# A two-chunk product in three TensorE passes: the low parts of two chunks as two 64-row tiles side by side

## The chip, the cores and the metric

The kernel runs on one core of one Trainium2 chip. The metric is the device time of one execution in microseconds, and the median of several runs is compared. A core has five engines that run their own queues in order: TensorE (matrix products; PE in the profile, its weight loads PEld), VectorE (DVE), ScalarE (ACT), GpSimd (POOL) and SyncE (SP, which issues most transfers). They meet at semaphores. Products of TensorE land in PSUM, in banks of 512 columns, and VectorE or ScalarE read them from there.

## What is computed

A small language-model tower over 32 sequences of 512 tokens: hashed embedding rows are projected to 256 channels, then comes a mixing block with gates and a running state, then a mixture of experts. The change is in the experts' first product. Cut from the reference:

```python
spikes_enc = jax.nn.sigmoid(inputs_embeds @ enc_W + enc_b)
cont = flat @ s2c_W + s2c_b                                   # n x 64
h = jax.nn.relu(jnp.einsum('nm,emh->enh', cont, We1) + be1[:, None, :])
expert_out = jnp.einsum('enh,ehm->enm', h, We2) + be2[:, None, :]
output_flat = jnp.einsum('enm,ne->nm', expert_out, gates)
```

There are 8 experts with 256 hidden units each. All experts are computed for all tokens, and the gates weigh them.

## The kernel before

**Tiling.** The work goes by batch, one sequence of 512 tokens each, 32 in all. The 2048 hidden units of the experts are 16 chunks of 128. For a chunk, `x_exp` of TensorE (L1400 and below) multiplies the weights `we1` (128 rows x 128 columns of the chunk) with `cont` of the batch (512 columns) into the PSUM bank `Y[ch % 2]`; `x_exp` of VectorE (L1147 to L1155) takes it out with bias, relu and gate into `hid[:, ch % 4]`; `x_sec` of TensorE (L1412 and below) multiplies two chunks of `hid` with `we2`.

**High and low parts.** A pass in the type float32r takes rounded numbers. To keep precision, both factors are split into a rounded high part and a rest, the low part. `cont` has 64 channels, so the 128 rows hold it twice: `conth` is the high part, `contl` the low part, both in rows 0 to 63 and again in 64 to 127. `we1` has its high part in rows 0 to 63 and its low part in rows 64 to 127; `late_experts` of VectorE (L861 to L867) makes them once, early in the run. So the pass with `conth` (L1409) gives high x high and low x high in one, and the pass with `contl` (L1410) gives the high x low product, and low x low on top:

```python
w = we1[:, ch * P:(ch + 1) * P]
mm(Y[ch % 2][:], w, conth[:], start=True, stop=False)
mm(Y[ch % 2][:], w, contl[:], start=False, stop=True).then_inc(w1_t.sem, 1)
```

Each `mm` issues a load of its weights and a pass. Two chunks take four passes.

**What waits for what.** VectorE's `x_exp` of chunk `ch` waits for `w1_t` (the chunk's second pass), for the gates `gb`, and from chunk 4 on for `w2_t` (that `hid[:, ch % 4]` has been read). TensorE's `x_exp` of chunk `ch` from 2 on waits for `hid_ok` at `ch - 1`, so until VectorE has emptied the bank with chunk `ch - 2`. `x_sec` of pair j waits for both `hid` of its pair.

**The order of the work.** Each engine runs a list of parts written out by hand: `FILL` for the first steps, `ORDER` for the 28 steps from 2 to 29, `DRAIN` for the end. A step mixes parts of different batches; letters say how far ahead a part's batch is (`x_` is one behind the step, `c_` one ahead). TensorE's list for a step begins

```python
"x_exp0 x_exp1 t_y0 x_exp2 x_exp3 c_us0 x_sec0 x_sec1 t_y1 x_exp4 x_exp5 c_us1 x_exp6 x_exp7 c_int0 "
"c_head0 c_head1 x_sec2 x_exp8 x_exp9 c_us2 c_head2 x_sec3 x_exp10 x_exp11 c_us3 c_head3 c_head4 "
```

and further on has `x_exp12 x_exp13 c_int3`, `c_head24` to `c_head31`, `h_eT t_xnT x_exp14 x_exp15 h_proj0`. VectorE's list for a step begins `x_exp0 x_exp1 l_st x_exp2 x_exp3 c_u0 l_norm c_u1 c_p0 x_exp4 x_exp5 x_exp6 c_u2 c_u3 x_exp7 c_p1 x_exp8 x_exp9`. Pair k below means chunks 2k and 2k + 1.

**Shapes on the array.** A product of 128 rows and 128 columns uses the whole array (128\*128 in the profile: rows of the weights, columns of the weights). Other parts use a piece of it: `c_us` (L1315, L1321) four tiles of 64\*64, `c_int` (L1330), `c_head` (L1340) and `x_sec` (L1417, L1421) tiles of 64 columns, `f_logit` (L1392) one of 64 rows, 64\*128. `t_y` (L1357), `h_proj` and `h_q` (through the helper at L273 to L275) use the whole array. Products in plain f32 run as two passes each, of twice the time per column.

Of the kernel before, what the change touches and what calls it, by code (L numbers as in the profile page):

```python
# [20 lines left out]
F32 = mybir.dt.float32  # L21
# [4 lines left out]
ALU = mybir.AluOpType  # L26

P = 128
# [6 lines left out]
H, M, E, HE = 512, 64, 8, 256  # L35
# [31 lines left out]
def tower(nc, A, out):  # L67
    with ExitStack() as ctx:
        def sb(name, shape, dt=F32):
            return ctx.enter_context(nc.sbuf_tensor(name, shape, dt))  # L70

        def sem(name):
            return ctx.enter_context(nc.semaphore(name))

        def per(name, n):
            return PerBatch(sem(name), n)
# [7 lines left out]
        we1raw = W[:, :, :].rearrange("p a b -> p (a b)")  # L84
        rw1raw = gb[:, 6, 0:M]
# [41 lines left out]
        rw1 = sb("rw1", [2 * M, M], F32R)  # L127
# [3 lines left out]
        we1 = sb("we1", [2 * M, E * HE], F32R)  # L131
# [65 lines left out]
        conth = sb("conth", [2 * M, S], F32R)  # L197
        contl = sb("contl", [2 * M, S], F32R)
# [22 lines left out]
        Y = [ctx.enter_context(nc.psum_tensor(f"Y{i}", [P, 512], F32)) for i in range(3)]  # L221
# [7 lines left out]
        late = sem("late")  # L229
# [31 lines left out]
        w1_t, hid_ok, w2_t, o_t, oT_ok = per("w1_t", 16), per("hid_ok", 16), per("w2_t", 16), per("o_t", 1), per("oT_ok", 2)  # L261
# [182 lines left out]

        NLOADS = 27
        LOADED = 16 * NLOADS
        FOLDED, CONSTS, LATE1 = 9, 9, 4
        LATE = 18
        block = ctx.enter_context(nc.Block())

        @block.sync
# [208 lines left out]
        def _(act):  # L660
# [129 lines left out]
            def w_late(b, u, half):  # L790
                act.wait_ge(late, LATE)

# [4 lines left out]
        def _(dve):  # L797
# [46 lines left out]
            for r in range(2):  # L844
                rows = slice(r * L, (r + 1) * L)
# [15 lines left out]
            def late_experts(b, u, half):  # L861
                dve.wait_ge(loaded, LOADED)
                for dst, src in ((we1, we1raw), (rw1, rw1raw)):
                    dve.tensor_copy(dst[:], src).then_inc(late, 1)
                dve.wait_ge(late, 2)
                for dst, src in ((we1, we1raw), (rw1, rw1raw)):
                    dve.tensor_tensor(dst[M:2 * M], src[M:2 * M], dst[M:2 * M].bitcast(F32), ALU.subtract).then_inc(late, 1)  # L867

            def late_rest(b, u, half):
                dve.tensor_scalar(encb[:], encb[:], 0.5, None, ALU.mult).then_inc(late, 1)  # L870
# [11 lines left out]
                dve.tensor_tensor(biasout[:], Y[2][0:E, 0:M], be2[:], ALU.add).then_inc(late, 1)  # L882
                dve.wait_ge(late, LATE - 2)
                for dst, src, high in ((encwl, encwr, encwh), (c2swl, c2swr, c2swh)):
                    dve.tensor_tensor(dst[:], src, high[:].bitcast(F32), ALU.subtract).then_inc(late, 1)
                dve.wait_ge(late, LATE)

# [309 lines left out]
            def w_loaded(b, u, half):  # L1197
                dve.wait_ge(loaded, LOADED)

            parts.update({"w_loaded": w_loaded, "late_experts": late_experts, "late_rest": late_rest})  # L1200
            run_all("dve", parts)

        @block.tensor
        def _(pe):
            mm = pe.matmul
# [9 lines left out]
            for j in range(2):  # L1215
                for t in range(2):
                    ins = mm(Y[j][:, 0:half_w], projc[:, t, :], wall[:, t, j * half_w:(j + 1) * half_w],
                             start=t == 0, stop=t == 1)
# [182 lines left out]
            def x_exp(b, u, half, ch):  # L1401

                if ch == 0:
                    pe.wait_ge(cont_ok.sem, cont_ok.at(b, 2))
                    pe.wait_ge(z_ok.sem, z_ok.at(b, 0))
                if ch >= 2:
                    pe.wait_ge(hid_ok.sem, hid_ok.at(b, ch - 1))
                w = we1[:, ch * P:(ch + 1) * P]
                mm(Y[ch % 2][:], w, conth[:], start=True, stop=False)  # L1409
                mm(Y[ch % 2][:], w, contl[:], start=False, stop=True).then_inc(w1_t.sem, 1)  # L1410

            def x_sec(b, u, half, j):  # L1412

# [18 lines left out]
            def x_dec(b, u, half, j):  # L1432
                pe.wait_ge(c2s_ok.sem, c2s_ok.at(b, 4))
                for c in range(2):
                    for k in range(4):
# [5 lines left out]
                               "h_ex": h_ex, "c_us": c_us, "c_int": c_int, "c_head": c_head, "c_hoT": c_hoT,  # L1441
                               "t_y": t_y, "t_xnT": t_xnT, "f_enc": f_enc, "f_s2c": f_s2c, "f_route": f_route, "f_logit": f_logit,
                               "f_gT": f_gT, "x_exp": x_exp, "x_sec": x_sec, "x_c2s": x_c2s,
                               "x_dec": x_dec}
            def w_late(b, u, half):
                pe.wait_ge(late, LATE)

# [53 lines left out]
```

## Time and profile before

| | us |
|---|---|
| median of 3 runs (lowest, highest) | 2129.37 (2128.61, 2130.55) |
| the profiled execution | 2124.78 |
| its span, first to last instruction | 2122.6 |
| TensorE, VectorE busy in it | 2031.1, 1673.3 |
| mean granted TensorE clock | 0.983 |

The profile was taken from one more execution. Its span is 2.2 us shorter than its own time, and its time 4.6 us shorter than the median of the runs. In the views below, times are in us from the first instruction unless ns stands there; a pass on TensorE is pipelined, so that its duration is longer than the distance to the next one, and that distance is what a pass costs in a row of passes. xN is a count of instructions, which a timeline merges where they follow each other with the same line. A bracket at the end of a row is the idle time of that engine just before it and what ended it.

### The profile page before, as it was taken

The numbers are of one execution on the slowest core, as the hardware profiler recorded it, in microseconds if no ns is written. First come the engines' busy times: TensorE is split into PE (matmuls) and PEld (weight loads), VectorE is DVE, ScalarE is ACT, GpSimd is POOL, SyncE is SP. The second block draws the span as 40 slices with busy tenths as digits, with TensorE's granted clock in tenths as the row PEclk, the third lists the DMA queues.
The fourth block names the chain that finished last, engine by engine and source line by source line (L and its number), as shares of the span: only waits on it lengthen the run. The fifth ranks groups of instructions, "written<-read, shape, count | busy, mean of one in ns | idle before, by whom it ended". The sixth has DMA issues, their size and how long they took to land.

```text
span 2122.6 us, 41936 instructions
## 1 busy us (share of the span) xinstructions
PE 2031.1 (96%) x14243; PEld 1361.7 (64%) x14243; DVE 1673.3 (79%) x4723; ACT 960.8 (45%) x2561; POOL 1056.4 (50%) x1166
## 2 busy tenths in 40 slices
PE   5789999999999999999999999999999999999996
PEld 3457666566666666766666666666666666676553
DVE  5567888888888888888888888888888888888754
ACT  2534445454444445444544444444544454454321
POOL 5553545644545654454564444565445456544412
PEclk8799999999999999999999999999999999999998
DMA  5121122222112222212222211222221222221111
GB/s 128 41 81 56 40 72 86 86 76 72 60 51 86 86 86 76 71 34 78 86 86 76 81 61 44 83 86 86 76 71 41 71 86 86 76 86 49 33 60 60
DMA packets 78276, 151.29 MB, mean 71 GB/s; under 512 B 11624, under 2 KB 62576, under 8 KB 73840
## 3 DMA queue, kind: packets, MB, share of 16 engines
q1 hardware_dynamic: 73968, 140.22, 21.2%
q0 software_dynamic: 4096, 8.40, 1.6%
q8 instruction: 114, 1.87, 0.4%
q14 instruction: 98, 0.80, 0.1%
HBM read 122.38 MB, written 26.21 MB: 70 GB/s over the span
## 4 chain that ended last, share of the span: by engine, by line
PE 74%; POOL 8%; issue 6%; DVE 4%; ACT 4%; DMA 4%; SPq 0%; POOLq 0%; DVEq 0%; ACTq 0%
PE Y L1437 10%; PE Y L1421 8%; PE X L273 6%; PE X L275 6%; PE X L274 6%; PE X L1381 5%; PE Y L1409 5%; PE X L1340 4%; PE Y L1410 4%; PE X L1357 3%; ACT hid L775 3%; PE X L1330 3%; POOL W L616 2%; POOL cbd L629 2%; DMA W<-gd 2%
## 5 line engine op out<-in xcount | busy, mean ns | idle before, releaser
L1154 DVE SCALAR_TENSOR_TENSOR hid<-Y,be1n,gb 128x512 f32<-128x512 f32 x512 | 368.5, 747 | 69.3 <-PE Y L1410 62.3
L732 ACT ACTIVATE W<-W,acol 128x64 f32<-128x64 f32 x1024 | 255.0, 334 | 259.4 <-POOL W L616 259.3
L582 POOL TENSOR_TENSOR rs<-vareps,mhalf 128x4 f32<-128x4 f32 x32 | 32.3, 1008 | 594.7 <-DVE vareps L912 594.7
L1421 PE MATMUL Y<-hid,we 128*64 128x512 f32 x1024 | 268.8, 612 | 1.5 <-DVE hid L1154 1.5
L1437 PE MATMUL Y<-decw,hid 128*128 128x256 f32 x1024 | 237.3, 385 | 4.8 <-ACT hid L775 1.5
L1409 PE MATMUL Y<-conth,we 128*128 128x512 f32 x512 | 233.8, 457 | 5.0 <-DVE hid L1154 3.2
L1437 PEld LDWEIGHTS Y<-decw,hid 128*128 128x128 f32 x1024 | 189.5, 190 | 37.3 <-ACT hid L775 13.4
L1410 PE MATMUL Y<-contl,we 128*128 128x512 f32 x512 | 202.3, 395 | 0.0
L629 POOL TENSOR_TENSOR cbd<-cst,blockmask 128x264 f32<-128x264 f32 x224 | 192.4, 881 | 4.9 <-DVE cst L1005 4.4
L1340 PEld LDWEIGHTS X<-vh,W 128*64 128x64 f32 x4096 | 147.2, 139 | 47.6 <-issue 26.0
L616 POOL TENSOR_TENSOR W<-W,future 128x512 f32<-128x512 f32 x128 | 163.7, 1288 | 16.7 <-DMA W<-gd 16.6
L897 DVE COPY kg<-X 128x400 f32<-128x400 f32 x128 | 73.1, 571 | 120.9 <-PE X L275 120.9
L739 ACT ACTIVATE num<-X 128x264 f32<-128x264 f32 x128 | 49.4, 386 | 258.8 <-PE X L1340 257.6
L573 POOL DMA_INDIRECT e<-in_emb,idxs x128 | 135.2, 1057 | 59.4 <-issue 31.1
L1409 PEld LDWEIGHTS Y<-conth,we 128*128 128x128 f32 x512 | 96.6, 189 | 95.0 <-issue 44.8
L1340 PE MATMUL X<-vh,W 128*64 128x33 f32 x4096 | 152.7, 223 | 0.0
L756 ACT ACTIVATE sp<-X,encb 128x512 f32<-128x512 f32 x128 | 88.4, 691 | 139.2 <-PE X L275 139.2
L595 POOL TENSOR_SCALAR vh<-v,rs,rsr 128x256 f32<-128x256 f32 x256 | 141.9, 566 | 7.2 <-POOL rsr L590 7.2
L1357 PE MATMUL X<-woutT,hoT 128*128 128x256 f32 x512 | 125.8, 389 | 1.0 <-DVE hoT L1059 1.0
L1357 PEld LDWEIGHTS X<-woutT,hoT 128*128 128x128 f32 x512 | 95.7, 192 | 38.3 <-issue 23.9
L675 ACT ACTIVATE hh<-X 128x256 f32<-128x256 f32 x128 | 49.1, 383 | 152.7 <-PE X L275 152.3
L1381 PE MATMUL X<-sp,s2cwh 128*128 128x512 f32 x256 | 115.2, 593 | 0.0
(239 smaller groups left out, 4593.4 us busy)
## 6 DMA issues: line engine op xcount, KB each, us to landing
gb<-gs SPq DMA_DIRECT2D x32, 2048.0 KB, 7.2
W<-gd SPq DMA_DIRECT2D x128, 256.0 KB, 3.8
out<-z SPq DMA_DIRECT2D x32, 512.0 KB, 2.9
gdec<-dec SPq DMA_DIRECT2D x32, 256.0 KB, 3.2
decT<-gdec SPq DMA_DIRECT2D x32, 256.0 KB, 4.2
e<-in_emb,idxs POOLq DMA_INDIRECT x128, 2.7
W<-in_we SPq DMA_DIRECT2D x2, 512.0 KB
gb<-in_wall SPq DMA_DIRECT2D x1, 784.0 KB
```

The costliest lines, as they stand in the source:

```text
L595: pool.tensor_scalar(vh[:, r, c, :, 0:DV], v[:, c, :].rearrange("p (h d) -> p h d", d=DV), rs[:, u, c:c + 1], rsr[:, r, c:c + 1], ALU.mult ...
L616: pool.tensor_tensor(r, r, bc1(future[:], (P, NH, L)), ALU.add).then_inc(masked.sem, 1)
L629: pool.tensor_tensor(cbd[:, slot(s)].rearrange("p (g n) -> p g n", n=HW), bc1(cst[:, s - 1], (P, 2, HW)), blockmask[:].rearrange("p h d -> ...
L732: ins = act.activation(W[:, c, h * L:(h + 1) * L], W[:, c, h * L:(h + 1) * L], ACT.Exp, bias=acol[:, c, h:h + 1], scale=-1.0)
L1154: dve.scalar_tensor_tensor(out=hid[:, ch % 4, :], in0=Y[ch % 2][:], scalar=be1n[:, ch:ch + 1], in1=gb[:, ch // 2, :], op0=ALU.max, op1=ALU ...
L1340: ins = mm(X[2][r * L:(r + 1) * L, h * DV1:(h + 1) * DV1], W[:, c, h * L:(h + 1) * L], vh[:, r, c, h, :], start=False, stop=h == NH - 1)
L1357: ins = mm(X[3 + j][:, c * D:(c + 1) * D], hoT[:, k, (2 * j + c) * P:(2 * j + c + 1) * P], woutT[:, k, :], start=k == 0, stop=k == 1)
L1381: ins = mm(X[3][:], s2cwh[:, k, :], sp[:, k, :], start=k == 0, stop=k == 3)
L1409: mm(Y[ch % 2][:], w, conth[:], start=True, stop=False)
L1410: mm(Y[ch % 2][:], w, contl[:], start=False, stop=True).then_inc(w1_t.sem, 1)
L1421: mm(Y[2][x:x + M, :], we2[:, ch, :], hid[:, ch % 4, :], start=ch == 1, stop=j == NCH // 2 - 1).then_inc(w2_t.sem, 1)
L1437: ins = mm(Y[j][:, c * D:(c + 1) * D], hid[:, k, t:t + P], decw[:, k, :], start=k == 0, stop=k == 3)
```

## The change

In a pair of chunks, each chunk has its high x `conth` pass as before, and behind the odd chunk's come two passes of 64 rows: rows 0 to 63 of the even chunk's weights with rows 0 to 63 of `contl` into `Y[0]`, and rows 64 to 127 of the odd chunk's weights with rows 64 to 127 of `contl` into `Y[1]`. So that both halves are high parts, the odd chunks of `we1` have high and low exchanged: the low part is now in rows 0 to 63. `late_experts` does this with two subtractions of 64 rows, each over the 8 chunks of one parity (a pattern with strides), in place of one over all 16; `rw1` is as before. The counts of `late` rise by one. The low x low product falls away. `w1_t` is raised for both chunks by the two 64-row passes. Order tables, waits of `x_exp`, VectorE's `x_exp` and everything else are unchanged.

```diff
-        FOLDED, CONSTS, LATE1 = 9, 9, 4
-        LATE = 18
+        FOLDED, CONSTS, LATE1 = 9, 9, 5
+        LATE = 19
...
                 dve.wait_ge(late, 2)
-                for dst, src in ((we1, we1raw), (rw1, rw1raw)):
-                    dve.tensor_tensor(dst[M:2 * M], src[M:2 * M], dst[M:2 * M].bitcast(F32), ALU.subtract).then_inc(late, 1)
+                for r in range(2):
+                    rows = slice((1 - r) * M, (2 - r) * M)
+                    raw, high = (t.rearrange("p (n r k) -> p r n k", r=2, k=P)[rows, r] for t in (we1raw, we1[:, :]))
+                    dve.tensor_tensor(high, raw, high.bitcast(F32), ALU.subtract).then_inc(late, 1)
+                dve.tensor_tensor(rw1[M:2 * M], rw1raw[M:2 * M], rw1[M:2 * M].bitcast(F32), ALU.subtract).then_inc(late, 1)
...
                 if ch >= 2:
                     pe.wait_ge(hid_ok.sem, hid_ok.at(b, ch - 1))
-                w = we1[:, ch * P:(ch + 1) * P]
-                mm(Y[ch % 2][:], w, conth[:], start=True, stop=False)
-                mm(Y[ch % 2][:], w, contl[:], start=False, stop=True).then_inc(w1_t.sem, 1)
+                mm(Y[ch % 2][:], we1[:, ch * P:(ch + 1) * P], conth[:], start=True, stop=False)
+                if ch % 2:
+                    for k in range(2):
+                        rows = slice(k * M, (k + 1) * M)
+                        w = slice((ch - 1 + k) * P, (ch + k) * P)
+                        mm(Y[k][:], we1[rows, w], contl[rows], start=False, stop=True).then_inc(w1_t.sem, 1)
```

## Rows read from the trace of the kernel before

**Rows 1.** The page, busy time of each engine.
```profile
PE 2031.1 (96%) x14243; PEld 1361.7 (64%) x14243; DVE 1673.3 (79%) x4723; ACT 960.8 (45%) x2561; POOL 1056.4 (50%) x1166
```

**Rows 2.** Busy time by stretch, one steady step; after POOL the granted TensorE clock.
```profile
962.20:1024.40 62.20, 61.99 (x445) 42.15 (x444) 51.42 (x147) 29.97 (x82) 33.02 (x37) 1.00 0.24 74
```

**Rows 3.** The page, the chain that ended last, by engine.
```profile
PE 74%; POOL 8%; issue 6%; DVE 4%; ACT 4%; DMA 4%; SPq 0%; POOLq 0%; DVEq 0%; ACTq 0%
```

**Rows 4.** The page, costliest groups: busy us, mean ns of one, idle before.
```profile
L1154 DVE SCALAR_TENSOR_TENSOR hid<-Y,be1n,gb 128x512 f32<-128x512 f32 x512 | 368.5, 747 | 69.3 <-PE Y L1410 62.3
...
L1410 PE MATMUL Y<-contl,we 128*128 128x512 f32 x512 | 202.3, 395 | 0.0
```

**Rows 5.** Timeline of TensorE's passes in one step: start us, us, engine, line.
```profile
1032.81 0.39 PE L1410 MATMUL Y<-contl,we 128*128 128x512 f32 x1
...
1033.27 0.40 PE L1410 MATMUL Y<-contl,we 128*128 128x512 f32 x1
...
1033.87 0.61 PE L1321 MATMUL X<-qbd,kT 64*64 64x256 f32 x8
1034.41 0.50 PE L1409 MATMUL Y<-conth,we 128*128 128x512 f32 x1
1034.75 0.39 PE L1410 MATMUL Y<-contl,we 128*128 128x512 f32 x1
1034.98 0.40 PE L1409 MATMUL Y<-conth,we 128*128 128x512 f32 x1
1035.22 0.40 PE L1410 MATMUL Y<-contl,we 128*128 128x512 f32 x1
...
1037.31 0.50 PE L1409 MATMUL Y<-conth,we 128*128 128x512 f32 x1
...
1040.39 0.50 PE L1409 MATMUL Y<-conth,we 128*128 128x512 f32 x1
```

**Rows 6.** Timeline of TensorE's weight loads in the same step.
```profile
1033.59 0.21 PEld L1315 LDWEIGHTS X<-wv,kg 64*64 64x64 f32 x8 [0.37 <-issue]
...
1034.75 0.19 PEld L1409 LDWEIGHTS Y<-conth,we 128*128 128x128 f32 x1
```

**Rows 7.** Timeline of VectorE in the same step.
```profile
1024.05 1.41 DVE L1154 SCALAR_TENSOR_TENSOR hid<-Y,be1n,gb 128x512 f32<-128x512 f32 x2 [1.03 <-PE Y L1410]
...
1033.24 1.41 DVE L1154 SCALAR_TENSOR_TENSOR hid<-Y,be1n,gb 128x512 f32<-128x512 f32 x2
1035.18 0.75 DVE L1154 SCALAR_TENSOR_TENSOR hid<-Y,be1n,gb 128x512 f32<-128x512 f32 x1 [0.53 <-PE Y L1410]
...
1036.59 0.74 DVE L1154 SCALAR_TENSOR_TENSOR hid<-Y,be1n,gb 128x512 f32<-128x512 f32 x1
```

**Rows 8.** Timeline of weight loads where 64 rows end and the whole array follows.
```profile
1007.54 0.30 PEld L1392 LDWEIGHTS X<-rw,r1T 64*128 64x128 f32 x2
1007.86 0.19 PEld L273 LDWEIGHTS X<-eTh,wfh 128*128 128x128 f32 x1
```

**Rows 9.** Groups of TensorE by shape, the 64\*64 product of `c_us`.
```profile
L1321 PE MATMUL X<-qbd,kT 64*64 64x256 f32 x1024 | 87.9, 386 | 0.0
```

**Rows 10.** Timelines of VectorE and TensorE where `c_head24` waits for `W`.
```profile
1048.80 0.69 DVE L993 TENSOR_TENSOR W<-X,W 128x512 f32<-128x512 f32 x1 [0.75 <-ACT W L732]
...
1049.55 1.12 PE L1340 MATMUL X<-vh,W 128*64 128x33 f32 x32
```

**Rows 11.** Timelines of VectorE and TensorE: `hid` of pair 6 and pair 7.
```profile
1050.70 1.41 DVE L1154 SCALAR_TENSOR_TENSOR hid<-Y,be1n,gb 128x512 f32<-128x512 f32 x2
...
1052.43 0.39 PE L1409 MATMUL Y<-conth,we 128*128 128x512 f32 x1
```

**Rows 12.** Timeline of TensorE in the last batch, two pairs that follow each other.
```profile
2084.47 0.50 PE L1409 MATMUL Y<-conth,we 128*128 128x512 f32 x1
...
2086.61 0.50 PE L1409 MATMUL Y<-conth,we 128*128 128x512 f32 x1
```

**Rows 13.** The instruction of `late_experts` at L867: duration in ns, start us.
```profile
L867 DVE TENSOR_TENSOR we<-W,we x1: 2289/2289/2289, 44.1 to 44.1; 64x2048 fp32r<-64x2048 f32 x1
```

## The prediction

> **What bounds the kernel now.** I read the page first: TensorE is busy for 2031.1 us, 96% of the span [rows 1]. Then I cut out one steady step (the order table runs 28 times): of 62.20 us TensorE is busy for 61.99 at a granted clock of 1.00, VectorE for 51.42 [rows 2]. The chain that ended last is 74% TensorE and 4% VectorE [rows 3]. So in a step a saved or lost TensorE pass counts in full, and VectorE has some 11 us of air, though not at every point. The groups give the two sides of the product that is changed: TensorE's second pass of a chunk (L1410) lasts 0.395 us, and VectorE takes 0.747 for each `hid` (L1154), so 1.4 for a pair of chunks [rows 4]. The timelines of pairs 2 to 4 (chunks 4 to 9) of one step [rows 5 to 7] carry the rest.
>
> **TensorE's own work.** One whole-array pass starts 0.23 after the other (1034.75, 1034.98), its weights loaded behind the one before. The change takes a pass from each of 8 pairs in 32 batches: 256 x 0.23 = 59 us, if nothing else changed. But the shape changes, and the trace prices that. After the pass of 1033.27 the load of the 64\*64 shape starts at 1033.59, so 0.32 later and not beside it: 0.09 for emptying the array [rows 5, 6]. And the first pass in a new shape has its load in the open: 1034.41 to 1034.75 is 0.34, so 0.11 more than 0.23 [rows 5]. The trace has no step from 128\*128 to 64\*128, but it has the way back (L1392 to L273): loads that follow at 0.11 (two in 0.30 from 1007.54, so the last at 1007.65), then 0.21 to the load of the whole array [rows 8]. That is 0.10 again, so I take 0.09 each way; the ends are 0 (the shapes share a mode) and 0.10.
>
> Do the two tiles run side by side? Eight 64\*64 passes of 0.386 each lie within 0.61 at L1321 [rows 5, 9]; two of the four tiles lie above each other as the new ones do. I take full overlap; the other end is one after the other, 0.23 more a pair.
>
> A pair, from its first pass to the load of the next shape: before 3 x 0.23 + 0.32 = 1.01, after 0.23 + 0.32 + 0.11 + 0.23 + 0.09 = 0.98. Where another shape follows anyway the pair thus wins 0.03. Where the whole array follows, before it was 4 x 0.23 = 0.92 and after it is 0.98 + 0.11 = 1.09: it loses 0.17. By the order table, pairs 0 (`t_y`) and 7 (`h_proj`) lose, the six before `c_us` and `c_int` win: +0.34 - 0.18 = +0.16 us a step. The saved pass is spent on two changes of shape.
>
> **When the products arrive.** Before, VectorE could start on the even chunk 0.23 + 0.39 = 0.62 after the pair began, on the odd one at 1.09. Now both come at 0.23 + 0.32 + 0.50 = 1.05 (0.50 is the first pass in a new shape, 1034.41 [rows 5]). So the even one is 0.43 later, and the odd one waits behind it on VectorE. Behind pair 0 VectorE had idled 1.03 for it (1024.05 [rows 7]), so it starts 0.43 later; queued behind are `l_st`, on which POOL's `l_st` and then `l_norm` hang, the next pair, `c_u0`, `c_u1`, `c_p0`. They run without a gap up to pair 2, so all are 0.43 late.
>
> Who waits for that? Y is two banks: pass 1 of a pair needs the even `hid` of the pair before, pass 2 the odd one. A wake-up on TensorE costs 0.06 (W ends at 1049.49, L1340 starts at 1049.55 [rows 10]), on VectorE 0.04 (the pass of 1034.75 ends at 1035.14, `hid` starts at 1035.18). The walk through the step:
> - Pair 2 began at 1032.81 - 0.23 = 1032.58; TensorE is now 0.17 - 0.03 = 0.14 later, so 1032.72. Products at 1033.77, `hid` 1033.81 to 1035.22 (1.41 for two [rows 7]).
> - Pair 3: load due 1034.41 + 0.11 = 1034.52, but the even `hid` ends at 1034.55: 1034.61. Pass 2 would start at 1034.95; its load must wait until 1035.22 + 0.06 and takes 0.11: 1035.39, against 1034.98 before. **Stall 0.09 + 0.44.** The tiles load at 1035.71, TensorE leaves 0.60 late (1036.14 for 1035.54).
> - Its `hid` start at 1036.25 (before 1035.18); with `c_u2`, `c_u3` between, the odd one ends 1.07 later than before, 1038.40 for 1037.33. Pair 4 would load at 1037.31 + 0.60 = 1037.91 and start pass 2 at 1038.25; `hid` allows 1038.40 + 0.17 = 1038.57. **Stall 0.32.** TensorE is now 0.60 - 0.03 + 0.32 = 0.89 late.
> - Pairs 5 and 6 come 3 us and more after the pair before (1040.39 [rows 5]): -0.06. Pair 7: `hid` ends at 1052.11 [rows 11], so pass 2 at 1052.28 at best; it stood at 1052.43 and should come 0.23 earlier, at 1052.20: stall 0.08, and 0.17 for the whole array behind it.
>
> Sum of a step: 0.89 - 0.06 + 0.25 = **1.08 us, times 28 is 30**. Could an existing wait swallow it? `c_head24` and `c_int1` wait for ACT and POOL, but those chains start at `l_st` and are only 0.43 late where TensorE is 0.8: they get air, and give none back, as TensorE was 99.7% busy. The stall can be no less than nothing and hardly more than 1.5 a step (both waits of all three pairs).
>
> **Filling and draining.** In the last batch pairs of chunks follow at 2.14 (2084.47 to 2086.61 [rows 12]). Now pass 2 to pass 2 takes 0.32 + 0.50 + 0.04 + 1.41 + 0.17 = 2.44: 0.30 x 7 = 2 us. Batches 0, 29 and 30 have pairs at wider distances: I take 2 us for the three. `late_experts` splits one subtraction of 2.289 us over 64x2048 [rows 13] into two of half the size with strides: once, between 0 and 2.3 us (half the rate), nearest to the row 0.1. No DMA, POOL, SP or ACT instruction moves; the higher `late` counts change only which number is waited for.
>
> In all 30 + 4 = 34 us. The profiled execution took 2124.78, so 2159 for it; the median of the runs is 2129.37, 4.6 above, so **2163 us**.
>
> The Trainium skill speaks against the change too (TensorEngine Tiling (Array Packing), Performance Considerations, PSUM Bottleneck): tiling speeds up TensorE but not what empties PSUM, which may become the bottleneck. Here the trace agrees at pairs 2 to 4: 1.41 us of VectorE a pair beside 0.92 of passes. By that rule alone the saved passes of those pairs bring nothing, and the sum would be near the time of before.
>
> **Rivals.** A measurement of this kernel can tell about 0.2% (4.3 us) from no change.
> - *As worked out*: 0.72, own range 2150 to 2180.
> - *The stalls vanish* (VectorE catches up sooner than the rows let me see): only the shapes cost, 0.16 x 31 = 5 us: 2134. For it: VectorE idles 11 us a step; against: pair 3's second load was already held up (1034.75, just behind the `hid` that ends at 1034.65 [rows 6, 7]). 0.10.
> - *The other side: no emptying between whole array and 64-row tiles.* Then a pair takes 0.69, and the gain is up to 59 us: 2070. It decides only if VectorE keeps up: both products would come at 0.86, 0.24 late, pair 2's `hid` would end at 1034.89 and pair 3's pass 2 start at 1035.06, after 1034.98 as before: the 0.9 us won by then is gone, about 2131. For it: tiles can share the array's rows; against: rows 8. 0.10, half of it at 2131, half faster.
> - *The tiles run one after the other*: 59 us more, and each of two stalls 0.23 longer, 28 x 0.46 = 13: 34 + 72 = 106, 2235. For it: two tiles at one pass's full rate into the same columns of PSUM, which the 64\*64 rows (twice as long per column) don't show. 0.06.
> - *It doesn't do what it says*: the halves run as whole-array passes, four as before: 2129. 0.02.
>
> The Trainium skill (TensorE: Matmul & The Clock Gate, Part 3: Packing small matmuls) has tiles in different row groups run concurrently, four of 32 rows 3.07 times as fast. By that rule alone a pair is three passes, which is the 2070 of the third rival; that tiles overlap, rows 5 and 9 show too.
>
> **How the numbers follow.** Likeliest 2163. The range reaches down over the second and the half of the third rival to 2130, and up to 2184: 0.6 us a step more of stalls (17) and 2.3 for the strided subtraction, 2163 + 19, rounded. Left out are the 2070 and 2235 cases, the last rival and the tails of mine. Faster: 0.05 of the third rival. Same: 0.05 of it, 0.03 of the second at the edge, 0.02 of the last: 0.10. Slower: 0.72 + 0.07 + 0.06 = 0.85.
>
> **What would show it.** Two 64\*128 passes a pair at the same moment, their load 0.32 behind the whole-array pass; the load behind them 0.43 later; a step of 63.3 us; TensorE's loads at L1409 waiting for `hid` much more often, at pairs 3 and 4 by 0.3 to 0.5; VectorE's pairs of `hid` starting together. I am wrong if the tiles' load lies beside the pass ahead of it, if tiles follow each other, or if a step takes 62 us or less.

## The result, and the profile after

The changed kernel takes **2164.29 us** (median of 3 runs, 2164.02 to 2166.62) where the kernel before takes 2129.37: a ratio of 1.0165 [1.0148, 1.0183], so 35 us slower. The profiled executions stand further apart, 2166.62 and 2124.78 us, as that of before lies 4.6 below its median; their spans are 2164.8 and 2122.6.

The page after, busy time of TensorE and the groups of the two products and of `hid` (busy us, mean ns of one, idle before):
```profile
PE 2062.6 (95%) x14243; PEld 1325.4 (61%) x14243; DVE 1660.4 (77%) x4724; ACT 961.2 (44%) x2561; POOL 1057.5 (49%) x1166
...
L1157 DVE SCALAR_TENSOR_TENSOR hid<-Y,be1n,gb 128x512 f32<-128x512 f32 x512 | 368.1, 746 | 121.5 <-PE Y L1416 112.2
...
L1411 PE MATMUL Y<-conth,we 128*128 128x512 f32 x512 | 215.4, 475 | 15.6 <-DVE hid L1157 10.3
...
L1411 PEld LDWEIGHTS Y<-conth,we 128*128 128x128 f32 x512 | 89.5, 190 | 122.5 <-DVE hid L1157 106.3
...
L1416 PE MATMUL Y<-contl,we 64*128 64x512 f32 x512 | 128.9, 499 | 0.0
```
TensorE issues as many passes as before [rows 1], since two half tiles stand where two whole passes stood, and is 31.5 us longer at it. VectorE does the same 368 us of `hid`, but idles 121.5 ahead of it where it idled 69.3 [rows 4]; the loads of the first pass now wait 106.3 for `hid`, where it was 36.7. A steady step of after, for [rows 2]:
```profile
977.50:1040.80 63.30, 62.76 (x445) 40.64 (x443) 51.02 (x148) 29.97 (x80) 33.05 (x36) 1.00 0.24 75
```
The same clock and the same work in 63.30 us for 62.20. What the step loses is seen in the timeline of pairs 2 to 4 (all engines), which answers to [rows 5 to 7]:
```profile
1047.14 0.41 PEld L1411 LDWEIGHTS Y<-conth,we 128*128 128x128 f32 x2
...
1047.91 0.50 PE L1416 MATMUL Y<-contl,we 64*128 64x512 f32 x2
1048.42 0.46 PE L1318 MATMUL X<-wv,kg 64*64 64x132 f32 x8
1048.44 1.41 DVE L1157 SCALAR_TENSOR_TENSOR hid<-Y,be1n,gb 128x512 f32<-128x512 f32 x2
1049.25 0.19 PEld L1411 LDWEIGHTS Y<-conth,we 128*128 128x128 f32 x1 [0.39 <-DVE hid L1157]
...
1049.91 0.19 PEld L1411 LDWEIGHTS Y<-conth,we 128*128 128x128 f32 x1 [0.47 <-DVE hid L1157]
...
1050.34 0.49 PE L1416 MATMUL Y<-contl,we 64*128 64x512 f32 x2
...
1050.87 0.75 DVE L1157 SCALAR_TENSOR_TENSOR hid<-Y,be1n,gb 128x512 f32<-128x512 f32 x1 [1.01 <-PE Y L1416]
...
1052.28 0.75 DVE L1157 SCALAR_TENSOR_TENSOR hid<-Y,be1n,gb 128x512 f32<-128x512 f32 x1
1052.47 0.19 PEld L1411 LDWEIGHTS Y<-conth,we 128*128 128x128 f32 x1 [0.81 <-DVE hid L1157]
```
Two tiles take 0.50 us together, so they run side by side. VectorE starts on both products right behind them (1048.44) and not on the even one 0.43 earlier; pair 3's second load waits for that `hid` until 1049.91, 0.66 behind its first load, where 0.34 is the distance if nothing hinders it [rows 5].

Where do the 42.2 us between the two spans lie? The two kernels cut at the first pass of batches 1, 28, 29, 30 and 31 (columns as in [rows 2]), before and then after:
```profile
207.76:1900.40 1692.64, 1680.15 (x11963) 1134.42 (x11962) 1396.10 (x3942) 809.26 (x2161) 889.53 (x973) 1.00 0.24 73
1900.41:1963.23 62.82, 62.09 (x445) 41.84 (x444) 52.47 (x146) 30.00 (x81) 28.51 (x32) 1.00 0.21 64
1963.23:2024.50 61.27, 55.59 (x395) 35.48 (x393) 42.54 (x112) 21.24 (x57) 22.14 (x20) 0.97 0.22 72
2024.50:2074.65 50.15, 45.20 (x180) 26.36 (x180) 27.92 (x76) 9.20 (x16) 6.77 (x4) 1.00 0.14 53
2074.65:2122.60 47.95, 29.06 (x110) 15.10 (x110) 22.23 (x47) 5.17 (x8) 11.44 (x6) 0.86 0.07 23
```
```profile
210.88:1929.11 1718.23, 1699.57 (x11964) 1098.90 (x11963) 1385.23 (x3942) 809.37 (x2161) 890.36 (x973) 1.00 0.23 72
1929.11:1992.36 63.25, 62.74 (x446) 40.71 (x445) 51.34 (x146) 29.91 (x81) 28.43 (x32) 1.00 0.21 65
1992.36:2058.87 66.51, 59.47 (x395) 36.10 (x393) 41.38 (x112) 21.45 (x57) 22.14 (x20) 0.92 0.20 64
2058.87:2112.64 53.77, 47.11 (x180) 25.40 (x180) 27.82 (x76) 9.19 (x16) 6.77 (x4) 0.97 0.12 47
2112.64:2164.80 52.16, 31.65 (x110) 14.41 (x110) 22.28 (x47) 5.16 (x8) 11.45 (x6) 0.86 0.07 23
```
The 27 steady batches lose 25.6 us (0.95 each, 0.90 in the median). The four stretches from batch 28 to the end lose 13.5 (235.7 for 222.2), much more than the steady rate would give (3.8). The remaining 3.1 lie ahead of batch 1, 2.8 of them before the first expert pass, where only `late_experts` differs (two subtractions of 1.22 us for one of 2.289 [rows 13]); that first pass comes anywhere from 139.3 to 146.5 us in the kernels below, with the same code ahead of it, so this part cannot be told from chance.

### The profile page after: what moved, and what is told of

Same layout as the page of the kernel before. It is cut to its first block, busy times and chain, and to the rows that moved or that the text cites. A ratio compares the mean times of both kernels' runs of the same rounds, so it can differ in the third digit from the quotient of the medians.

```text
span 2164.8 us, 41937 instructions
## 1 busy us (share of the span) xinstructions
PE 2062.6 (95%) x14243; PEld 1325.4 (61%) x14243; DVE 1660.4 (77%) x4724; ACT 961.2 (44%) x2561; POOL 1057.5 (49%) x1166
## 4 chain that ended last, share of the span: by engine, by line
PE 74%; issue 6%; DVE 6%; POOL 6%; ACT 4%; DMA 3%; SPq 0%; POOLq 0%; DVEq 0%; ACTq 0%
PE Y L1443 10%; PE Y L1427 8%; PE X L273 6%; PE X L275 6%; PE X L274 6%; PE X L1384 5%; PE Y L1411 5%; PE X L1343 4%; PE Y L1416 4%; PE X L1360 4%; ACT hid L775 3%; DVE hid L1157 2%; PE X L1333 2%; POOL cbd L629 2%; POOL W L616 2%
## 5 line engine op out<-in xcount | busy, mean ns | idle before, releaser
L1157 DVE SCALAR_TENSOR_TENSOR hid<-Y,be1n,gb 128x512 f32<-128x512 f32 x512 | 368.1, 746 | 121.5 <-PE Y L1416 112.2
L1411 PE MATMUL Y<-conth,we 128*128 128x512 f32 x512 | 215.4, 475 | 15.6 <-DVE hid L1157 10.3
L629 POOL TENSOR_TENSOR cbd<-cst,blockmask 128x264 f32<-128x264 f32 x224 | 185.1, 851 | 10.8 <-DVE cst L1008 8.8
L616 POOL TENSOR_TENSOR W<-W,future 128x512 f32<-128x512 f32 x128 | 171.3, 1347 | 15.5 <-DMA W<-gd 15.3
L1411 PEld LDWEIGHTS Y<-conth,we 128*128 128x128 f32 x512 | 89.5, 190 | 122.5 <-DVE hid L1157 106.3
L1416 PE MATMUL Y<-contl,we 64*128 64x512 f32 x512 | 128.9, 499 | 0.0
L273 PE MATMUL X<-wfh,eTh 128*128 128x512 f32 (+1 forms) x256 | 111.5, 435 | 6.1 <-DVE eTl L893 2.9
```

Source lines behind the costliest of these rows:

```text
L273: mm(dst, wh, xh, start=start, stop=False)
L616: pool.tensor_tensor(r, r, bc1(future[:], (P, NH, L)), ALU.add).then_inc(masked.sem, 1)
L629: pool.tensor_tensor(cbd[:, slot(s)].rearrange("p (g n) -> p g n", n=HW), bc1(cst[:, s - 1], (P, 2, HW)), blockmask[:].rearrange("p h d -> ...
L1157: dve.scalar_tensor_tensor(out=hid[:, ch % 4, :], in0=Y[ch % 2][:], scalar=be1n[:, ch:ch + 1], in1=gb[:, ch // 2, :], op0=ALU.max, op1=ALU ...
L1411: mm(Y[ch % 2][:], we1[:, ch * P:(ch + 1) * P], conth[:], start=True, stop=False)
L1416: mm(Y[k][:], we1[rows, w], contl[rows], start=False, stop=True).then_inc(w1_t.sem, 1)
```

## The experiments

Step times below are the median distance from one batch's pair 0 to the next in the trace (62.64 before, 63.54 after); "the end" is from batch 28's pair 0 to the end of the span (222.2 and 235.7). Profiles are single executions; a time, a median of several runs.

**One part at a time: the wait, the shape, the saved pass.** First the lateness alone, the kernel before with VectorE's even product waiting for the odd chunk:
```diff
-                dve.wait_ge(w1_t.sem, w1_t.at(b, ch + 1))
+                dve.wait_ge(w1_t.sem, w1_t.at(b, ch + 2 - ch % 2))
```


> The kernel before with its four whole-array passes and their order; only VectorE's even chunk waits for the odd chunk's signal too. So the even product is used 0.47 us later (0.62 to 1.09 after the pair begins), and TensorE's work is the same. If the late even product is what costs (my theory): pair 3 is held up by 0.31 and pair 4 by 0.09 a step, 28 x 0.40 = 11 us, and about 4 in the last batches: about 2144 us. If lateness is free and only the change of shape costs: 2129.

Measured: 2142.56, ratio 1.0044 [1.0026, 1.0063]. The stalls come where they were expected (pair 3's second load is 0.41 later, which leaves `c_int0` 0.29 late; `c_us2` to `x_sec4` are 0.45 late), but the step is only 0.1 longer, 62.75: from `c_int1` on 0.3 of it is gone. The end costs 234.0, so 11.8 more: most of what the wait costs is there. The expected 2144 came about by another split, 11 us in the steps and 4 at the end.

Then the shape alone, the odd chunk's second pass on one tile of 64 rows (the low 64 rows of its low part left out):
```diff
-                mm(Y[ch % 2][:], w, contl[:], start=False, stop=True)
+                rows = slice(0, M if ch % 2 else P)
+                mm(Y[ch % 2][:], w[rows], contl[rows], start=False, stop=True)
```


> The kernel before, but the odd chunk's second pass is one tile of 64 rows (the odd chunk's low x low product is left out): no pass saved, the even product as early as before, two more changes of shape a pair. By my price of a change (0.09 for emptying, 0.11 for the load in the open): +0.20 for the six pairs with another shape behind them, +0.40 for the two with the whole array behind them, 2.0 us a step, 64 us in all: about 2193. If whole array and 64-row tiles need no emptying: at most the open loads, and near 2129.

Measured: 2175.5, ratio 1.0194 [1.0155, 1.0233]. The price of a change of shape is as worked out: TensorE is 0.40 later behind pair 0, where the whole array follows, and 0.19 to 0.20 later behind each pair that another shape follows. Up to `x_sec4` that makes 1.36; at `c_int1` it is 1.04, and the step ends 1.41 longer (64.05), not 2.0. The end costs 226.9, only 4.7 more.

Then the saved pass without the shape: the even chunk keeps one whole-array pass (its low part is left out), with the even product early, and the same with it late:
```diff
-                mm(Y[ch % 2][:], w, conth[:], start=True, stop=False)
-                mm(Y[ch % 2][:], w, contl[:], start=False, stop=True).then_inc(w1_t.sem, 1)
+                if ch % 2 == 0:
+                    mm(Y[0][:], w, conth[:], start=True, stop=True).then_inc(w1_t.sem, 1)
+                else:
+                    mm(Y[1][:], w, conth[:], start=True, stop=False)
+                    mm(Y[1][:], w, contl[:], start=False, stop=True).then_inc(w1_t.sem, 1)
```


> Three whole-array passes a pair, no tiles: the even chunk's low pass is left out, so the even product is ready after its first pass, 0.23 earlier than before. A pass saved, no change of shape, no lateness: 256 x 0.23 = 59 us, so about 2070 by every theory in which TensorE bounds the steps; if VectorE already bounds them, less is gained.

> As the three whole-array passes with the even low pass left out, but VectorE's even chunk waits for the odd chunk's signal, at 0.86 after the pair began in place of 0.62. By my walk of the third rival the 0.24 of lateness takes back all of the saved passes: about 2131. If lateness of 0.24 is free: 2070.

Measured: 2123.69 (ratio 0.9960 [0.9939, 0.9981]) and 2132.0 (1.0008 [0.9987, 1.0028]). The first is a plain miss: eight passes fewer in a step, 1.84 us, and the step is 62.28, 0.4 shorter. The second came out as expected but not for the reason given: its step is 62.42, so the lateness costs 0.1 there, and 9.2 us at the end (234.0 for 224.8). By their ratios the three parts (wait, shape, saved pass) are +9, +41 and -8 us, 42 together, which their intervals cannot tell from the 35 of the whole change. The waits of TensorE in the run with the even product early show what holds it (us in all, times, longest):
```profile
PE X L1330 <- POOL cbd L629: 15.7, 27, 3.2
PE X L1330 <- ACT num L739: 11.5, 30, 0.6
PE X L1315 <- DVE W L993: 9.2, 12, 2.6
```
In the kernel before the first line reads:
```profile
PE X L1330 <- POOL cbd L629: 3.8, 2, 2.1
```
And GpSimd's `c_qd`, from which that `c_bd` follows in GpSimd's queue, waits for the decay transfer in nearly every step (the same run):
```profile
POOL qd L623 <- DMA decT<-gdec: 60.2, 29, 3.1
```
This points to a second ring (a chain of waits that closes from one step to the next) of some 62.3 us that does not pass through the pairs: the decay transfer, GpSimd's `c_qd`, masks, `l_gain` and `c_bd`, then ScalarE's `c_exp3` and VectorE's `c_p3`.

**Is it that ring?** The same three passes, with most of an operation of 2.38 us taken out of GpSimd's part of the ring (`ln_b` is left out of the output):
```diff
-                pool.tensor_tensor(z[:], z[:], bc1(lnb[:], (P, NT, D)), ALU.add).then_inc(gg_ok.sem, 1)
+                pool.tensor_tensor(z[:, 0, 0:1], z[:, 0, 0:1], lnb[:, 0:1], ALU.add).then_inc(gg_ok.sem, 1)
```


> As the run with three whole-array passes a pair and the even product early (2123.7, where 2070 was expected), and with l_gain's second operation on GpSimd (2.38 us a step) cut to one column, so that ln_b is left out of the output. Theory: a second ring of about 62.3 us, through the decay transfer, GpSimd's c_qd, masks, l_gain and c_bd to ScalarE and VectorE, bounds the step; with 2.4 us less in it the saved passes count, step 60.7 to 61.3, 2080 to 2098. Rival: something else holds the step at 62.3 (the transfer itself, or VectorE's queue), and the time stays at 2118 to 2125.

Measured: 2080.1, ratio 0.9780 [0.9745, 0.9814], a step of 61.34. With GpSimd quicker, the same three passes run 43 us faster. So it is shown that GpSimd's work holds the step of the three-pass run at 62.3, and why the saved passes brought no more than 0.4 us a step. The other members of the ring are argued from the rows. Nor are all 43 us the saved passes': the same cut was not run in the kernel before, and the nearest to it, the next run, gives that kernel 14 us with its four passes.

**The ring shortened, in both kernels, with nothing left out.** `l_gain` in two parts, the multiply in GpSimd's idle time ahead of `c_qd`:
```diff
-                "l_st c_mask0 c_mask1 c_bd1 c_qd c_mask2 l_gain c_bd2
+                "l_st c_mask0 c_mask1 c_bd1 l_gain0 c_qd c_mask2 l_gain1 c_bd2
...
-                x_exp6 x_exp7 c_int0 c_head0 c_head1 x_sec2 x_exp8
+                x_exp6 x_exp7 x_sec2 c_int0 c_head0 c_head1 x_exp8
```


> The kernel before, with GpSimd's second ring shortened and nothing left out: l_gain is cut in two parts, its multiply stands ahead of c_qd (in the 2.3 us in which GpSimd waits for the decay transfer) and its add behind c_mask2, and x_sec2 goes ahead of c_int0 on TensorE. The masks and chunk sums behind c_qd come some 1.8 us earlier. My theory: TensorE's wait at c_int1 for GpSimd's c_bd, .3 a step, and some .1 to .2 at c_head24 are then gone: 2117 (2113 to 2123). Rival: those waits are not GpSimd's to give, or c_qd .5 us later costs as much: 2127 to 2132.

> The changed kernel with the same two edits as the run before it. My theory: in the changed kernel TensorE comes late enough to c_int1 that nothing of that wait is left, so that the edits give it little: 2160 (2156 to 2165), and the change, made in a kernel that has no such wait to swallow its lateness, costs 40 to 46 us instead of 35. Rival: the change costs the same 35 us in either kernel, as nothing was swallowed, and this run lies 35 above the run before it.

Measured: **2115.12**, ratio 0.9934 [0.9919, 0.9949], a step of 62.15: by its ratio the kernel before becomes 14 us faster (12 beside the 2126.88 that it took in the same session), and this version beats both. The run has two edits, but in its trace nothing of TensorE up to `x_sec4` moves by more than 0.04 save the two that changed places (`c_int0` and `x_sec2`, with the first `c_head`), while the `c_bd` of GpSimd come 1.8 us earlier, and 0.35 of the 0.49 that the step gains comes at `c_int1`: so the gain is GpSimd's. The changed kernel with the same edits takes 2182.69, 1.0243 [1.0225, 1.0261]: 18 above the change alone, where 4 below was expected; made in this kernel, the change costs 68 us. Up to pair 6 its pairs stand where those of the changed kernel do, within 0.05 (`c_int1` at 21.21 us in both): nothing of the wait at `c_int1` was left to give, as the theory had it. What follows is new: from `hid` of chunk 11 on VectorE is 0.60 later. `l_sum` stands in front of it. Its line in the two kernels with the ring shortened, before and changed (min/median/max in ns):
```profile
L1192 DVE TENSOR_TENSOR z<-z,h x32: 1212/1218/1872, 225.8 to 2105.4; 128x1024 f32<-128x1024 f32 x32
```
```profile
L1195 DVE TENSOR_TENSOR z<-z,h x32: 1215/2123/2364, 232.6 to 2182.7; 128x1024 f32<-128x1024 f32 x32
```
The timeline of the second shows the neighbour, GpSimd's `c_mask3`:
```profile
1066.83 1.28 POOL L616 TENSOR_TENSOR W<-W,future 128x512 f32<-128x512 f32 x1
1067.08 2.12 DVE L1195 TENSOR_TENSOR z<-z,h 128x1024 f32<-128x1024 f32 x1
```
Begun beside a GpSimd mask, `l_sum` lasts 2.1 us instead of 1.2, and `c_p3` behind it on VectorE comes late.

**The same pair of operations explains the swallowed 0.3.** Around `c_int1` in the kernel before (timeline; GpSimd's three `c_bd` are one line):
```profile
1041.52 3.15 POOL L629 TENSOR_TENSOR cbd<-cst,blockmask 128x264 f32<-128x264 f32 x3
...
1041.82 1.54 DVE L1190 TENSOR_TENSOR z<-z,h 128x1024 f32<-128x1024 f32 x1
...
1042.92 1.06 PE L1421 MATMUL Y<-hid,we 128*64 128x512 f32 x4
...
1044.02 0.20 PEld L1330 LDWEIGHTS X<-cbd,qd 128*64 128x64 f32 x4 [0.92 <-POOL cbd L629]
```
Cut to the first two of them the line reads, before and after:
```profile
1041.52 2.45 POOL L629 TENSOR_TENSOR cbd<-cst,blockmask 128x264 f32<-128x264 f32 x2
```
```profile
1056.65 1.47 POOL L629 TENSOR_TENSOR cbd<-cst,blockmask 128x264 f32<-128x264 f32 x2
...
1057.73 1.47 DVE L1193 TENSOR_TENSOR z<-z,h 128x1024 f32<-128x1024 f32 x1
1058.07 1.74 POOL L629 TENSOR_TENSOR cbd<-cst,blockmask 128x264 f32<-128x264 f32 x1
...
1058.37 1.06 PE L1427 MATMUL Y<-hid,we 128*64 128x512 f32 x4
...
1059.12 0.28 PEld L1333 LDWEIGHTS X<-cbd,qd 128*64 128x64 f32 x4 [0.57 <-issue]
```
Before, `l_sum` falls on the second `c_bd`, which `c_int1` needs, and draws it out to 1.7 us: TensorE's load comes 1.10 behind the start of `x_sec4`. After, VectorE's queue is later, `l_sum` falls on the third one, and the load comes 0.75 behind it. The lateness itself moved the collision away from TensorE's path; that gave the load 0.3 us back, 0.23 of which is still there at `x_sec5`. This is not the chance of one step: before, `l_sum` falls on the second `c_bd` in 20 of the 27 steady steps, after in 2, and in all steps where it does not, before as after, the load stands 0.75 behind `x_sec4`.

It also qualifies the two runs on the ring. With three passes and the even product early, `l_sum` falls on the second `c_bd` in all 27 steps (the load 1.55 behind `x_sec4` in the median); in the runs in which GpSimd's part is shorter it never does (0.75). So the collision, some 1 us on GpSimd, is a part of that ring of 62.3, and no run parts what the shorter chain gave from what came of the collision's new place.

**Pairs further apart.** The changed kernel, and as a control the kernel before, with `c_int0` and eight of the `c_head` between pairs 2, 3 and 4:
```diff
-                c_us1 x_exp6 x_exp7 c_int0 c_head0 c_head1 x_sec2 x_exp8 x_exp9 c_us2 c_head2 x_sec3
+                c_us1 c_int0 c_head0 c_head1 c_head2 c_head3 x_exp6 x_exp7 x_sec2
+                c_head4 c_head5 c_head6 c_head7 x_exp8 x_exp9 c_us2 x_sec3
```


> The changed kernel, with c_int0 and c_head0 to 3 ahead of chunk 6 and c_head4 to 7 ahead of chunk 8 in TensorE's order, so that pairs 2, 3 and 4 lie further apart and VectorE has time for the later even product. My theory: the stalls at pair 3 (some .5 a step) and pair 4 vanish, .6 to .85 a step less whatever a later wait already swallowed of them (.3 at most): step 62.7 to 63.0, time about 2147 (2140 to 2152). Rival one: the lateness is only moved to another place, 2164. Rival two: the order itself is worse by what c_us2 and x_sec2 come later, over 2164; the control run tells that.

> Control: the kernel before with the same order of TensorE as the spaced run. If the order gains nothing by itself, 2128 to 2132. If it is better or worse by itself, the gain of the spaced run has to be read against this number.

Measured: 2212.53, ratio 1.0389 [1.0363, 1.0414], and 2151.76, 1.0109 [1.0076, 1.0143]. A miss on both sides: the order costs 21 us by itself, and in it the change costs 61 and not 35. Pair 3's second pass does come 0.10 behind its first now, without a stall, but pair 4's still waits (0.87 behind its first), and `l_sum` again lasts 2.07 us in the median where it takes 1.22 in the control: the collision of the run before, reached by another way.

**The end.** Why 13.5 us there? The order of the last batches, written by hand, puts other work between the two chunks of some pairs, so I kept those pairs whole, first in TensorE's order alone and with `t_y0`, `t_y1` ahead of a pair, then with `t_y` behind it and VectorE's order to match, and that also in the kernel before (the diff shows the second form):
```diff
-                x_exp0@29 t_y0@30 x_exp1@29 t_y1@30 x_exp2@29
+                x_exp0@29 x_exp1@29 t_y0@30 t_y1@30 x_exp2@29
...
-                x_exp6@30 t_y1@31 x_exp7@30 x_exp8@30 x_sec2@30 x_exp9@30 x_exp10@30 x_sec3@30 x_exp11@30
+                x_exp6@30 x_exp7@30 t_y1@31 x_exp8@30 x_exp9@30 x_sec2@30 x_exp10@30 x_exp11@30 x_sec3@30
```


> The changed kernel, with the pairs kept whole in the hand-written order of the last batches (x_exp0 and x_exp1, 10 and 11, 12 and 13 of batch 29, and 6 and 7, 8 and 9, 10 and 11 of batch 30, with nothing between their two chunks). My theory: of the 42 us between the two profiled spans some 13.5 lie behind the start of batch 28's successor, because there the even product waits for an odd chunk that stands behind other work; with the pairs whole that falls by 6 to 10 us, so about 2156 (2153 to 2159), with the steady step unchanged at 63.5. Rival: the last batches cost what they cost for another reason (the later even product itself, in a stretch where VectorE has no slack), and the splits do not matter: 2164 (2161 to 2167).

> The changed kernel with the pairs of batches 29 and 30 kept whole in TensorE's order of the last batches, and chunks 10 and 11 of batch 29 and 6 and 7, 8 and 9 of batch 30 also next to each other in VectorE's order; unlike the first such run, t_y0 and t_y1 come behind the pair and not ahead of it (there TensorE waited 2.2 us for hid at chunk 8 behind a t_y1 moved forward). If the split pairs are what makes the last batches lose 13.5 us, 2154 to 2159. If the even product's place in VectorE's queue costs there whether the pairs are split or not, 2161 to 2167.

> Control: the kernel before with the same order of the last batches. If that order alone is neutral, 2127 to 2132; if it helps or hurts by itself, the run before it is read against this one.

Measured: 2163.9 (1.0162 [1.0134, 1.0190]), 2163.66 (1.0165 [1.0141, 1.0189]), and 2127.89 for the control (1.0004 [0.9989, 1.0019]). My theory fell: whole pairs give nothing back that these intervals (some 6 us to each side) could show. What does lie in the end, by the stretches above: TensorE's busy time grows by 9.0 us (201.0 for 191.9), its idle time by 4.5. At the steady 0.72 a batch (19.4 in 27) 2.9 of the busy time are the passes. The other 6 are the same instructions at a lower granted clock: by the clock's record TensorE works 15.9 us of the end at 1.2 GHz, half of full clock, and 3.4 before, and 12.5 us at half clock hold 6.2 us of loss. Cut into tens, the end of before has one such stretch up to 2103, at 0.83; after has four, of which the first is:
```profile
2012.36:2022.36 10.00, 7.00 (x58) 4.06 (x58) 5.00 (x9) 2.41 (x9) 6.14 (x7) 0.66 0.00 0
```
It begins with a wait for `c_bd`, in which the clock falls, and then runs at 1.2 GHz until 2020 (the timeline, and the busy time in twos). The kernel before has that wait too, 2.12 us, and 3.4 us at that clock behind it.
```profile
2014.52 1.15 PE L1333 MATMUL X<-cbd,qd 128*64 128x264 f32 x4 [2.52 <-POOL cbd L629]
...
2016.49 1.95 PE L1427 MATMUL Y<-hid,we 128*64 128x512 f32 x4
...
2021.22 0.50 PE L1411 MATMUL Y<-conth,we 128*128 128x512 f32 x1 [0.84 <-DVE hid L1157]
```
```profile
2016.00:2018.00 2.00, 2.00 (x18) 0.99 (x18) 0.00 (x0) 1.75 (x8) 2.00 (x4) 0.50 0.00 0
2018.00:2020.00 2.00, 2.00 (x17) 1.24 (x13) 0.00 (x0) 0.39 (x1) 0.50 (x1) 0.50 0.00 0
```
Four passes of `x_sec` take 1.95 us there and 1.08 at full clock. That the late product lengthens the end is shown by the runs with the wait alone (11.8 us) and with it beside three passes (9.2). That it does so by bringing the clock down is not shown: with three passes and the even product early TensorE works as long at 1.2 GHz there (16.6 us), at an end of 224.8, and no run held the clock fixed. What sets off the slow stretches stays open.

## Why the prediction came out as it did

The forecast was 2163, the time 2164.29, but two of its terms were wrong in opposite ways, so that the nearness is in part luck. Lateness below is against the kernel before, counted from pair 0 of a step, in the median of the steady steps.

- **What a pair costs TensorE.** The prices held: the tiles load 0.325 behind the whole-array pass, run side by side, and pairs lose 0.17 or win 0.03 (pair 1 is 0.17 later, `c_us0` 0.14). The run with the shape alone shows the same price again. The third rival (no emptying) and the fourth (tiles one after the other) are out, and so are the second, as the stalls came, and the last, as the tiles are 64 rows high.
- **The later even product and the stalls.** Pair 3's first load +0.20, its second +0.52 (worked out 0.20 and 0.53: 1035.28 for 1034.75), `c_int0` +0.59 (0.60), the odd `hid` of pair 3 +1.06 (1.07), `c_us2` behind pair 4 +0.94 (0.89). So the walk through the step was right as far as `x_sec4`, 20 us into it.
- **"They get air, and give none back, as TensorE was 99.7% busy" is the step that failed.** TensorE is 0.90 late at `x_sec4`, 0.67 at `x_sec5` behind `c_int1`, and 0.39 behind `c_head24`: two existing waits swallow about half. The wait at `c_int1` was there in the kernel before, only not as idle time: the passes' ends are modelled, and `x_sec4`'s covers it. The load's own row names it, `[0.92 <-POOL cbd L629]`. And GpSimd's chain is not 0.43 late there but 0.1 early, as `c_qd` waits for a transfer. Then TensorE is 0.51 late at pair 7, which adds 0.39 where 0.25 was worked out. The net is 0.90 for 1.08.
- **"In a step a saved or lost TensorE pass counts in full"** fell with the three-pass run. Lost time counts for the larger part (1.41 of 2.0 us with the shape alone), saved time does not (0.36 of 1.84): behind TensorE's 62.6 us stands the ring of 62.3. The 2070 of the third rival was therefore out of reach whatever the tiles did; 2124 was the best that saving these passes gave in this order of work.
- **Filling and draining was mis-sized:** 4 us, and the stretches from batch 29 on lose 13.1. The distance in the last batch was right (pairs follow at 2.42 for 2.14, worked out 2.44), but its first two pairs lose over 1 us each, and its stretch 4.2 where 2 was taken. The wider distances of batches 29 and 30 did not help: the two lose 5.2 and 3.6 where 2 was taken for them and batch 0. Some 6 of the 13.1 are lost at the lower clock.
- `late_experts` is 2 x 1.22 for 2.289: +0.15, where 0.1 was taken.
- Set against the stretches: 27 steady batches at 1.08 make 29.2, and 25.6 was measured; the last step and the 4 us make 5.1 from batch 28 on, and 13.5 was measured. The profiled executions differ by 41.8, not 34, while the medians differ by 34.9: that the median came so close owes something to the runs that were profiled. The upper end of the range, 2184, is 2 above its own sum (2163 + 19).

By the Trainium skill (TensorEngine Tiling (Array Packing), Key Properties) a change of tiling mode drains TensorE. The rows agree: a 64-row load stands 0.32 behind the whole-array pass, never 0.23, and the run with the shape alone pays 0.19 and more in each pair.

## What to carry to other kernels

Count a change of array shape like a pass: here two changes and an open load ate the pass that was saved, and joining two results under one completion made the earlier one late, which by itself cost about what the saved passes by themselves gave (9 and 8 us by the ratios). Before a saved pass is booked, ask which ring stands next behind the bound, and look for it in the releasers of the loads and not in the busy share, which hid a wait of 0.3 us. GpSimd and VectorE work that collides belongs on that list: moving one GpSimd multiply into an idle gap, with `x_sec2` put ahead to make room, gave 14 us, where eight passes fewer in every step gave 8.

## What the hardware showed that was not expected

VectorE's `l_sum`, an addition of two tensors of 128x1024, lasts 1.22 us where it lies clear, 1.54 beside GpSimd's `c_bd`, and 2.12 when GpSimd's `c_mask3` began 0.25 before it; a `c_bd` beside it goes from 0.75 to 1.74. So the two operations take turns: 2.12 is the 1.03 that `c_mask3` still had to run and another 1.09, and 1.54 is the 0.45 that was left of the first `c_bd` and the same 1.09.

The Trainium skill (SBUF — State Buffer, SBUF: two separate sides) has this as an exclusive lock: a VectorE instruction with two SBUF inputs and a GpSimd instruction that reads SBUF block each other for a whole instruction. The rows agree, with that 2.12 for 1.22 and with 1.74 for 0.75 on GpSimd's side.
